# The issue order of all four engines rewritten in a four-layer graph network

### What does this kernel compute?

```python
# layer 0: hypergraph convolution twice, H = (adj != 0)
m = Be[:, :, None] * jnp.einsum('nce,nch->neh', H, xw)
out = Dn[:, :, None] * jnp.einsum('nce,neh->nch', H, m)
h = jax.nn.relu(hypergraph_conv(x, adj, W1, b1)); h = layer_norm(h, gamma, beta)
y = hypergraph_conv(h, adj, W2, b2) + x
# layer 1: graph attention
e = jax.nn.leaky_relu(Wh1 + jnp.swapaxes(Wh2, 1, 2), negative_slope=0.2)
attention = jax.nn.softmax(jnp.where(adj > 0.5, e, NEG_INF), axis=1)
h_prime = jax.nn.elu(jnp.einsum('bst,bto->bso', attention, Wh))
# layer 2: graph convolution
agg = jnp.tanh(jnp.einsum('bnm,bmo->bno', norm, x @ W) + b)
# layer 3: weights from q . (adj @ (k * mask)), softmax over nodes, times v
w = inv_scale * mask * jnp.einsum('bid,bid->bi', q, agg)
L = jax.nn.softmax(w, axis=1)[:, :, None] * v
# between the layers
x = _layernorm(x + layer(x, ...), axis=-1)
```

### Which lines change?

The four lists are replaced. No step, instruction or buffer is added or taken away; each engine does the same steps in another order. On TensorE the first `S_product` comes ahead of three warm-up products, `D_rows:2` and `S_product:2` ahead of `px:1`, `wa_product` (the attention columns) behind `h:1`, and `x1T:2` ahead of `wh1_rows:1`. On VectorE `W1_low`, `D_inv:2`, `r_low_front` and `smask_cols` come earlier and `mask_of:2`, `mask_of:3` later. On ScalarE `beta_W2`, `S_of:2`, `ATd_of:1`, `ATd_of:3`, `adjTm_of:3` come earlier, `GCN_high`, `x2_of:3`, `r_sq:3` and the early `adjTm_of` later. On GpSimd `W2_low` comes ahead of `r_low_back:0`, and `deg_rsqrt:2` and `AT_of:3` earlier.

```diff
--- before.py
+++ after.py
@@ -5,42 +5,40 @@
 CORES = 8
 GROUP = 2
 PE_ORDER = """
-    warm:0 warm:1 warm:2 warm:3 warm:4 Dn_cols:0 S_product:0 Dn_cols:1 warm:5 D_rows:0 S_product:1 D_rows:1 px:0
-    Dn_cols:2 S_product:2 px:1 h:0 wa_product D_rows:2 W2_sums Dn_cols:3 h:1 qk_product D_rows:3 px:2 y:0
-    S_product:3 ss:0 h:2 px:3 py:0 y:1 ss:1 h:3 x1T:0 py:1 y:2 ss:2 wh:0 x1T:1 wh1_rows:0 py:2 y:3 ss:3 wh:1
-    wh1_rows:1 py:3 x1T:2 hp:0 wh:2 x1T:3 wh1_rows:2 hp:1 wh:3 nx:0 wh1_rows:3 hp:2 agg:0 nx:1 hp:3 agg:1 nx:2
-    x3T:0 z:0 agg:2 u:0 nx:3 x3T:1 wrow:0 z:1 agg:3 u:1 v:0 wrow:1 x3T:2 v:1 pcols:0 z:2 u:2 x3T:3 z:3 pcols:1
-    wrow:2 u:3 v:2 wrow:3 pcols:2 v:3 pcols:3
+    warm:0 warm:1 S_product:0 warm:2 warm:3 Dn_cols:0 warm:4 Dn_cols:1 D_rows:0 S_product:1 px:0 Dn_cols:2 warm:5
+    D_rows:1 D_rows:2 S_product:2 px:1 h:0 W2_sums h:1 wa_product px:2 Dn_cols:3 qk_product y:0 S_product:3 D_rows:3
+    ss:0 h:2 px:3 py:0 y:1 ss:1 h:3 py:1 x1T:0 y:2 ss:2 wh:0 wh1_rows:0 x1T:1 py:2 y:3 ss:3 wh:1 x1T:2 wh1_rows:1 py:3
+    hp:0 wh:2 hp:1 wh1_rows:2 x1T:3 wh:3 nx:0 hp:2 wh1_rows:3 agg:0 nx:1 hp:3 agg:1 nx:2 x3T:0 z:0 agg:2 u:0 nx:3 x3T:1
+    z:1 wrow:0 agg:3 u:1 v:0 x3T:2 pcols:0 wrow:1 z:2 v:1 u:2 x3T:3 pcols:1 z:3 u:3 wrow:2 v:2 wrow:3 pcols:2 v:3
+    pcols:3
 """
 DVE_ORDER = """
-    const HT_of:0 HT_of:1 loops D_inv:0 D_inv:1 PT_of:0 HT_of:2 PT_of:1 W1_low px_low:0 D_inv:2 HT_of:3 W2_sum
-    px_low:1 wa_cols W2_center mask_of:0 mask_of:1 D_inv:3 PT_of:2 r_low_front:0 mask_of:2 px_low:2 h_var:0
-    PT_of:3 r_low_front:1 y_of:0 v0:0 px_low:3 h_var:1 norm0:0 y_of:1 mask_of:3 r_low_front:2 v0:1 x1_low:0
-    r_low_front:3 h_var:2 norm0:1 y_of:2 leaky:0 v0:2 x1_low:1 e_rec:0 h_var:3 smask_cols norm0:2 y_of:3 leaky:1
-    v0:3 x1_low:2 e_rec:1 v1:0 norm0:3 v1_stat:0 x1_low:3 leaky:2 v1:1 norm1:0 e_rec:2 v1_stat:1 nx_low:0 leaky:3
-    v1:2 norm1:1 agg_b:0 e_rec:3 v1_stat:2 nx_low:1 v2_stat:0 norm1:2 v1:3 norm2:0 agg_b:1 nx_low:2 v1_stat:3
-    x3_low:0 v2_stat:1 agg_b:2 norm1:3 norm2:1 uz:0 nx_low:3 w_max:0 x3_low:1 v2_stat:2 agg_b:3 p_row:0 uz:1
-    norm2:2 w_max:1 v2_stat:3 p_row:1 x3_low:2 norm2:3 v3:0 uz:2 x3_low:3 w_max:2 v3:1 uz:3 p_row:2 w_max:3
-    norm3:0 norm3:1 p_row:3 v3:2 v3:3 norm3:2 norm3:3
+    const HT_of:0 HT_of:1 loops D_inv:0 D_inv:1 PT_of:0 HT_of:2 W1_low D_inv:2 PT_of:1 px_low:0 HT_of:3 PT_of:2 W2_sum
+    px_low:1 mask_of:0 W2_center r_low_front:0 wa_cols D_inv:3 mask_of:1 r_low_front:1 px_low:2 PT_of:3 h_var:0 y_of:0
+    smask_cols mask_of:2 px_low:3 v0:0 h_var:1 norm0:0 y_of:1 r_low_front:2 v0:1 r_low_front:3 x1_low:0 norm0:1 h_var:2
+    y_of:2 leaky:0 v0:2 e_rec:0 x1_low:1 h_var:3 norm0:2 mask_of:3 y_of:3 leaky:1 v0:3 e_rec:1 x1_low:2 v1:0 norm0:3
+    v1_stat:0 x1_low:3 leaky:2 v1:1 norm1:0 e_rec:2 v1_stat:1 nx_low:0 v1:2 leaky:3 norm1:1 agg_b:0 e_rec:3 v1_stat:2
+    nx_low:1 v2_stat:0 norm1:2 v1:3 norm2:0 agg_b:1 nx_low:2 v1_stat:3 x3_low:0 v2_stat:1 agg_b:2 norm1:3 norm2:1 uz:0
+    nx_low:3 x3_low:1 v2_stat:2 w_max:0 agg_b:3 norm2:2 p_row:0 uz:1 v2_stat:3 x3_low:2 w_max:1 v3:0 norm2:3 p_row:1
+    uz:2 x3_low:3 v3:1 w_max:2 uz:3 p_row:2 w_max:3 norm3:0 norm3:1 p_row:3 v3:2 v3:3 norm3:2 norm3:3
 """
 ACT_ORDER = """
-    S_of:0 W1_high x2_of:0 S_of:1 ATd_of:0 px_high:0 beta_W2 gamma_W2 px_high:1 x2_of:1 r_of:0 r_high:0 S_of:2
-    W2_high r_of:1 r_sq:0 r_sq:1 uv_raw px_high:2 adjTm_of:0 GAT_high x2_of:2 S_of:3 h_mean2:0 r_high:1 GCN_high
-    x2_of:3 r_of:2 px_high:3 r_sq:2 h_mean2:1 r_high:2 norm0:0 r_of:3 adjTm_of:1 r_sq:3 x1_high:0 r_high:3
-    h_mean2:2 norm0:1 wh_cols:0 score_of:0 adjTm_of:2 x1_high:1 e_exp:0 ATd_of:1 h_mean2:3 UV_high wh_cols:1
-    norm0:2 score_of:1 wh_scaled:0 e_exp:1 x1_high:2 h_neg:0 h_exp:0 wh_scaled:1 norm0:3 ATd_of:2 wh_cols:2
-    x1_high:3 score_of:2 h_neg:1 h_exp:1 norm1:0 e_exp:2 wh_cols:3 wh_scaled:2 nx_high:0 score_of:3 h_neg:2
-    h_exp:2 norm1:1 e_exp:3 tanh:0 nx_high:1 wh_scaled:3 h_neg:3 norm1:2 h_exp:3 norm2:0 nx_high:2 tanh:1
-    x3_high:0 ATd_of:3 adjTm_of:3 z_of:0 norm1:3 tanh:2 norm2:1 nx_high:3 x3_high:1 z_of:1 p_exp:0 tanh:3 norm2:2
-    p_exp:1 x3_high:2 p_cols:0 z_of:2 norm2:3 x3_high:3 p_cols:1 norm3:0 p_exp:2 z_of:3 p_exp:3 p_cols:2 norm3:1
-    p_cols:3 norm3:2 norm3:3
+    S_of:0 W1_high S_of:1 beta_W2 px_high:0 gamma_W2 S_of:2 x2_of:0 ATd_of:0 px_high:1 r_of:0 r_high:0 x2_of:1 x2_of:2
+    W2_high r_of:1 px_high:2 r_sq:0 uv_raw r_high:1 r_sq:1 S_of:3 h_mean2:0 adjTm_of:0 GAT_high px_high:3 r_of:2 r_sq:2
+    r_high:2 h_mean2:1 ATd_of:1 norm0:0 r_of:3 x1_high:0 r_high:3 h_mean2:2 norm0:1 GCN_high wh_cols:0 x2_of:3
+    score_of:0 r_sq:3 x1_high:1 e_exp:0 adjTm_of:1 wh_scaled:0 h_mean2:3 norm0:2 wh_cols:1 ATd_of:2 score_of:1 UV_high
+    e_exp:1 adjTm_of:2 x1_high:2 h_neg:0 h_exp:0 wh_scaled:1 norm0:3 wh_cols:2 x1_high:3 score_of:2 h_neg:1 h_exp:1
+    e_exp:2 norm1:0 wh_cols:3 wh_scaled:2 ATd_of:3 nx_high:0 h_neg:2 score_of:3 adjTm_of:3 h_exp:2 norm1:1 e_exp:3
+    tanh:0 nx_high:1 wh_scaled:3 h_neg:3 norm1:2 h_exp:3 norm2:0 nx_high:2 tanh:1 x3_high:0 z_of:0 norm1:3 tanh:2
+    norm2:1 nx_high:3 x3_high:1 z_of:1 p_exp:0 tanh:3 norm2:2 x3_high:2 p_cols:0 norm2:3 p_exp:1 z_of:2 x3_high:3
+    p_cols:1 z_of:3 p_exp:2 p_exp:3 p_cols:2 p_cols:3 norm3:0 norm3:1 norm3:2 norm3:3
 """
 POOL_ORDER = """
-    identity HTB_of:0 HTB_of:1 deg_rsqrt:0 AT_of:0 HTB_of:2 deg_rsqrt:1 AT_of:1 beta_sum HTB_of:3 xb_of:0 xb_of:1
-    r_low_back:0 W2_low sq_sum:0 AT_of:2 sq_sum:1 h_rstd:0 r_low_back:1 xb_of:2 GAT_low scale0:0 h_rstd:1
-    r_low_back:2 sq_sum:2 scale0:1 h_rstd:2 r_low_back:3 deg_rsqrt:2 sq_sum:3 scale0:2 h_rstd:3 xb_of:3 UV_low
-    scale0:3 v1_sum:0 GCN_low scale1:0 AT_of:3 v1_sum:1 deg_rsqrt:3 scale1:1 v1_sum:2 v2_sum:0 scale1:2 scale2:0
-    v1_sum:3 v2_sum:1 scale1:3 scale2:1 v2_sum:2 scale2:2 v2_sum:3 scale2:3 scale3:0 scale3:1 scale3:2 scale3:3
+    identity HTB_of:0 deg_rsqrt:0 HTB_of:1 HTB_of:2 AT_of:0 beta_sum HTB_of:3 AT_of:1 deg_rsqrt:1 deg_rsqrt:2 xb_of:0
+    xb_of:1 W2_low r_low_back:0 sq_sum:0 sq_sum:1 h_rstd:0 r_low_back:1 AT_of:2 xb_of:2 GAT_low scale0:0 h_rstd:1
+    sq_sum:2 r_low_back:2 AT_of:3 scale0:1 h_rstd:2 r_low_back:3 sq_sum:3 scale0:2 h_rstd:3 xb_of:3 UV_low scale0:3
+    v1_sum:0 GCN_low scale1:0 deg_rsqrt:3 v1_sum:1 scale1:1 v1_sum:2 v2_sum:0 scale1:2 scale2:0 v1_sum:3 v2_sum:1
+    scale1:3 scale2:1 v2_sum:2 scale2:2 v2_sum:3 scale2:3 scale3:0 scale3:1 scale3:2 scale3:3
 """
```

### What does the profiler show before the change?

The page is one execution under the profiler, slowest core; times in us unless marked ns, Lnnn a source line. Parts: engine busy times, 40 slices in busy tenths (PEclk is TensorE's granted clock), DMA queues, the critical chain, the costliest instruction groups (busy, mean ns, idle before and its releaser), DMA issues.

```text
span 120.1 us, 2072 instructions; the slowest of 8 cores (115.5 to 120.1 us)
## 1 busy us (share of the span) xinstructions
PE 95.0 (79%) x636; PEld 86.7 (72%) x636; DVE 81.5 (68%) x255; ACT 69.7 (58%) x167; POOL 72.0 (60%) x120
## 2 busy tenths in 40 slices
PE   6901999999999997989872799785998999999000
PEld 5801999899999996979751797575896979897000
DVE  1202677869833749759679656788799988899830
ACT  4011369939979378556465947895978443543030
POOL 2200585987989689488593793758787264404340
PEclk9985559999999999999999558999999999999955
DMA  3999987910000000000000000000000000002232
GB/s 69 59 253 275 170 86 196 341 48 0 0 0 5 3 0 0 3 0 5 0 0 0 0 0 0 0 3 0 5 0 0 0 0 5 0 0 79 98 87 90
DMA packets 5499, 5.65 MB, mean 47 GB/s; under 512 B 1136, under 2 KB 4464, under 8 KB 5488
## 3 DMA queue, kind: packets, MB, share of 16 engines
q1 hardware_dynamic: 5488, 5.52, 20.4%
HBM read 4.47 MB, written 1.05 MB: 46 GB/s over the span
## 4 chain that ended last, share of the span: by engine, by line
PE 17%; POOL 16%; issue 15%; DVE 13%; DMA 10%; SPq 8%; ACT 7%; POOLq 5%; DVEq 4%; ACTq 0%
DMA raw_gat<-in_gat_w 10%; PE ps L299 6%; POOL rstd L1027 5%; PE ps L398 3%; DVEq L671 2%; POOL VY L1001 2%; SPq L265 2%; DVE FT_lo L602 2%; POOL w_lo L956 2%; POOLq L1013 2%; DVE VY L704 2%; SPq L270 2%; PE ps L421 2%; POOLq L1026 1%; PE ps L452 1%
## 5 line engine op out<-in xcount | busy, mean ns | idle before, releaser
L1025 POOL TENSOR_TENSOR vare<-mv,eps 128x2 f32<-128x2 f32 x16 | 3.2, 202 | 18.7 <-DVE mv L629 18.7
L626 DVE BATCH_NORM_STATS2 bn<-VY 128x6 f32<-128x256 f32 x32 | 12.0, 416 | 2.6 <-POOL VY L996 1.6
L1027 POOL TENSOR_TENSOR rstd<-vare,neg_half 128x2 f32<-128x2 f32 x16 | 11.4, 714 | 2.6 <-issue 0.5
L916 ACT ACTIVATE X<-VY,nmr,rstd 128x256 f32<-128x256 f32 x16 | 9.5, 595 | 5.6 <-POOL nmr L1030 5.6
L602 DVE TENSOR_TENSOR FT_lo<-ps,FT_hi 128x512 fp32r<-128x512 f32 x16 | 10.8, 676 | 2.6 <-ACT FT_hi L797 2.4
L797 ACT ACTIVATE FT_hi<-ps 128x512 fp32r<-128x512 f32 x16 | 9.5, 592 | 2.9 <-PE ps L421 1.5
L398 PE MATMUL ps<-w_hi,r_hi 128*128 128x258 f32 x32 | 9.6, 299 | 0.6 <-DVE r_lo L611 0.6
L979 POOL TENSOR_TENSOR HTB<-HT,Binv 128x256 f32<-128x256 f32 x4 | 2.9, 726 | 11.8 <-DVE Binv L574 11.8
L299 PE MATMUL ps<-wuv_hi,FT_hi 128*128 128x256 f32 x32 | 9.5, 296 | 0.0
L299 PE MATMUL ps<-FT_hi,w_hi 128*128 128x256 f32 x32 | 9.3, 291 | 0.0
L398 PE MATMUL ps<-w_lo,r_hi 128*128 128x258 f32 x32 | 9.0, 283 | 0.0
(11 more groups left out here) (148 smaller groups left out, 354.2 us busy)
## 6 DMA issues: line engine op xcount, KB each, us to landing
raw_w<-in_w_t SPq DMA_DIRECT2D x2, 512.0 KB, 6.8
out_x<-X SPq DMA_DIRECT2D x4, 256.0 KB, 2.7
X<-in_x SPq DMA_DIRECT2D x1, 768.0 KB, 10.2
raw_qk_t<-in_wqk_t SPq DMA_DIRECT2D x1, 512.0 KB, 6.5
adjT<-in_adj_t SPq DMA_DIRECT2D x1, 384.0 KB, 8.9
X<-in_x SPq DMA_DIRECT2D x1, 256.0 KB, 6.9
raw_gat_t<-in_gat_w_t SPq DMA_DIRECT2D x1, 256.0 KB, 10.1
raw_gat<-in_gat_w SPq DMA_DIRECT2D x1, 256.0 KB, 11.5
```

The costliest lines, as they stand in the source:

```text
L626: T.bn_stats(bn6[:, layer, g, q, :], V[:, g, q, :])
L916: A(X[:, g, G - 1, :], V[:, g, G - 1, :], ACT.Identity, scale=rstd[:, layer, g, G - 1:G], bias=nmr[:, layer, g, G - 1:G]).then_inc(s_xna[l ...
L1025: P.tensor_tensor(vare[:, layer, g, :], mv[:, layer, g, :, 1], eps[:], ALU.add)
L1027: P.tensor_tensor(rstd[:, layer, g, :], vare[:, layer, g, :], neg_half[:], ALU.pow).then_inc(s_rstd[layer], 1)
```

### What were the times without the change?

| what | value |
|---|---|
| time, median of 2 runs | 124.86 us (124.8 to 124.93) |
| the profiled execution, its own time | 122.16 us |
| its span on core 0, the slowest | 120.1 us |
| spans of the 8 cores | 115.5 to 120.1 us |
| TensorE matmul busy | 95.0 us (79%) |
| VectorE, ScalarE, GpSimd busy | 81.5, 69.7, 72.0 us |
| mean granted clock, cores 0 and 6 | 0.904, 0.949 |

### What was expected?

From about 12 us TensorE was taken to set the pace, so only its idle stretches, clock and tail could move the time. Terms -0.3, +0.5, -0.5 and -0.7 gave about -1.0, so 123.9 us, between 121.2 and 126.3.

### Did it help?

Faster: a run takes 2.8% less time than it did.

The changed kernel takes 118.98 us (median of 11 runs, 118.32 to 119.31), the kernel before 124.52 us in the same comparison (10 runs, 121.72 to 128.72). The ratio is 0.972 with a 95% interval of 0.967 to 0.977; it leaves out the slow executions of either kernel (over 1.5% above its fastest one, or with one die longer at a lower clock), which is why it is nearer to 1 than the ratio of the two medians. The profiled execution took 119.10 us. The prediction had 123.9 us.

The account below looks back on a forecast made before the run.

Parts of the forecast that it names:

- The hole in the middle: TensorE idle in 64 to 66 us, then at clock 0.50; forecast to stay, with one more ScalarE mask charged +0.5 us.
- The product with the attention columns: On TensorE, no longer ahead of a ready product; waits of 0.3 us, estimated up to 1 us elsewhere, saved: -0.5 us.
- The first half-clock stretch: TensorE idle from about 6.3 to 11.6 us, then at clock 0.50; forecast to stay, new list gaining only 0.3 us.
- The last masks leave ScalarE's path: Ahead of the first copy for the last layer; masks of 0.7 us each go, counted as -0.7 us in all.
- The tail: End of the kernel, one chain per group; forecast to stay, no change in time.
- The range: Whole kernel between 121.2 and 126.3 us; near 121 if the first half clock went, 3 us of 6 coming back.
- The way on the slower side: A new idle stretch bringing a third half-clock stretch: about 127.5 us; slower by over 2% had chance 0.11.

### Why was the prediction wrong?

**The main cause.** VectorE's passes over the attention scores no longer stand still behind GpSimd. In the kernel before, the second group's masked score pass (it adds the mask to the scores of one graph, from two SBUF tiles) took 2.25 us where its twin on the other graph took 0.28 us, because it began while GpSimd ran a 2.53 us pass that makes a low part of the last layer's weights, and it ended only after that. TensorE waited 3.07 us for what came behind it, and on six of eight cores it then worked for a while at the granted clock 0.50 (1.2 GHz). The new ScalarE list makes the matching high part (`UV_high`) after the second group's scores, so GpSimd's pass begins when the score passes are through; they take 0.29 and 0.28 us, TensorE's hole is 1.88 us, and one core of eight gets the half clock behind it. With that one step put back in the changed kernel the time was 122.37 us and the ratio to the kernel before 0.998 (0.987 to 1.009), where the changed kernel has 0.972: without it the gain is gone. With it and the last group's squares (`r_sq:3`) moved in the kernel before, and nothing else, the kernel took 119.96 us, 0.970 of before (0.940 to 0.999). Moving `UV_high` alone in the kernel before was not run.

The Trainium skill, page "SBUF — State Buffer", section "SBUF: two separate sides", says that VectorE and GpSimd share a pair of ports, that an instruction of VectorE with two SBUF inputs contends for it with a GpSimd one that reads SBUF, and that the later one is blocked for the whole of the other's instruction. The traces agree: the held pass ended 0.15 us after GpSimd's (64.38 and 64.23 us), and in the changed kernel a VectorE subtraction with one input in PSUM, begun at 62.37 us in the middle of GpSimd's pass (60.51 to 62.86 us), took 0.69 us, as it does elsewhere (its mean is 0.68 us).

**The hole in the middle stays, since VectorE's list has the same order there, and a mask more on ScalarE makes it 0.5 us longer.** This is the step that failed. It was true that the hole ends with VectorE's masked scores and the low part behind them, and that VectorE's order is the same there but for a reciprocal of 0.13 us; it was false that its time would be. The pass of 2.25 us was read as VectorE's own work, and the hole as given by VectorE's list. The evidence stood in the profile before: eight instructions of one form with a median of 0.29 us and a maximum of 2.25 us, and GpSimd's 2.53 us across it. Instead of +0.5 us, the stretch from the first product with W2 to the one behind the hole fell by 2.9 us, from 36.16 to 33.25 us (medians of 8 cores), and the half clock behind the hole went from five of the six cores that had it. The mask did come to stand there, 0.68 us at 61.18 us, ahead of the copy that TensorE waits for; it is part of the 1.88 us that are left and did not keep the hole at its length.

**The product with the attention columns no longer waits for its load ahead of a ready one: -0.5 us, from a wait of 0.3 us on core 0 and up to 1 us on others.** The waits were there and went: TensorE waited 0.3, 1.5 and 1.2 us for that load on three cores before, next to nothing on the five others, and on none after. The stretch from the first group's product with W1 to the one with W2 fell from 11.3 to 10.4 us, but most of that is work that the new list puts elsewhere: two steps of transposes (`D_rows:2`, `D_rows:3`), 0.41 and 0.38 us on core 0. No gain of 0.5 us at the end is shown: with the new start of all lists alone, which has this step, the kernel took 1.009 of before (0.994 to 1.024).

**The first half-clock stretch stays, and the new start gives 0.3 us.** No gain from the start is to be seen, and the reading of the clock there was uncertain, as told below. The first product with W1 came at 16.5 to 19.4 us before and at 18.6 to 20.9 us after. The median over the cores is 19.3 to 19.7 us in the three kernels with the new start that were profiled and 17.7 to 18.7 us in the five with the old one, so the new start is later by about 1 us. Why was not traced.

**The last masks leave ScalarE's path: -0.7 us.** Not seen. From the product behind the hole to the end TensorE took 42.4 us before on the two cores without a half-clock stretch in the middle, and 42.9 to 43.0 us after on the seven without one. It stands idle there for 5.7 to 5.8 us instead of 4.2, with a new wait of 1.41 us ahead of the fourth group's product with the attention weights. The tail, of which the prediction said that it stays, is part of that stretch. What the half clock costs shows on the same rows: the one core that still had it took 44.6 us.

**The range.** It was held on the fast side by the first half-clock stretch only. The way to 119 us that was open, the hole in the middle with the half clock behind it, had been priced as a fixture. The way on the slower side, a new idle stretch of two or more microseconds with a half clock behind it, did not come.

What stays open: what the low parts of `r`, the hidden features of the first layer, add to the 2.9 us in the middle. Four of them also fell, from a mean of 1.48 to 0.77 us on core 0, and the two longest before, of 2.81 and 1.76 us, lay beside GpSimd passes. The score passes bring most of it: with `UV_high` and the last group's squares alone moved in the kernel before, the long low parts of `r` stayed (2.0 to 2.8 us and 1.76 us), both score passes took 0.29 us, and the middle stretch fell by 2.4 us, to 33.72 us. The squares moved alone, which frees only the first group's pass, brought 0.5 us there and nothing at the end (1.004 of before, 0.995 to 1.012).

### What carries over to other kernels?

Before an instruction's duration goes into a sum, compare it with the others of its form: where the maximum is several times the median, look at what GpSimd does beside it, since the busy time in the profile includes standing still. A change of order on one engine can shorten an instruction on a second by moving one on a third, and it is worth more still where TensorE works at the half clock behind the idle time, as six of eight cores did here. Moving the long pass must also find it a place: held back by a high part that ScalarE makes behind the scores, and with the last squares moved too, it gave 3%; moved one place later on GpSimd's own list it gave 1.9 us in one stretch and lost 1.8 us in the next.

### What did the runs show of the hardware that was not expected?

The granted clock of a stretch did not always tell the speed of the products in it. Timeline rows of the changed kernel and of the kernel before, core 0, the first group's eight products with the node features:

```profile
14.82 1.90 PE L370 MATMUL ps<-PT,X 128*128 128x128 f32 x8
```

```profile
15.21 1.91 PE L372 MATMUL ps<-PT,X 128*128 128x128 f32 x8
```

The windows give the clock as 1.00 for the first and 0.50 for the second, and both took 1.9 us; the second group takes 1.06 us for the same eight, in both kernels. So in the changed kernel, too, these products ran at the pace of the lower level, although the strip of the clock shows 9 from the start: ahead of the first fall, the duration of a known product is the better witness than the strip.

Which VectorE instruction is held depends on a few tenths of a microsecond. The masked pass was held for about 2 us in the kernel before; with one step moved it was the pass ahead of it, with the leaky slope, 0.43 us alone, that took 2.33 us in one run (the high part put back in the changed kernel) and 2.60 us in another (the squares moved in the kernel before) beside GpSimd passes of 2.35 us, and ended 0.28 us after them in both. It has both inputs in one SBUF tile. An experiment that names its victim by instruction can so miss while its mechanism holds: the hole behind it is what to forecast.

An instruction with a single SBUF input can be held in the same way. In the changed kernel, core 0, the mask from `adjT` took 1.38 us beside a GpSimd pass and ended 0.15 us after it, where the three others of its form took 0.28 us:

```profile
29.01 1.27 POOL L959 TENSOR_TENSOR r_lo<-r,r_hi 128x512 fp32r<-128x512 f32 x1
29.05 1.38 DVE L595 TENSOR_SCALAR negb<-adjT 128x256 f32<-128x256 f32 x1
```
